# 16x16 base blocks spread through DRAM, two tile visits a turn, and first operands left in place

### What is the reference?

```python
q = silu(causal_dwconv(x @ Wq)); k = silu(causal_dwconv(x @ Wk)) * DK**-0.5; v = silu(causal_dwconv(x @ Wv))
alpha = sigmoid(x @ Wa + ba); beta = sigmoid(x @ Wb + bb)
def step(S, inps):                       # scanned over the 2048 tokens, per batch and head
    qt, kt, vt, at, bt = inps
    err = einsum('bhvk,bhk->bhv', S, kt) - vt
    S = at * S - bt * (err outer kt)
    return S, einsum('bhvk,bhk->bhv', S, qt)
o = (layernorm over a head of o) * ln_w + ln_b
out = (o * sigmoid(x @ Wg)) @ Wo
# with xn = layernorm(x): result = x + attention(xn) + experts(xn)   (16 experts, top 4, 512 tokens)
```

### What was edited?

The blocks solved on GpSimd are 16x16 in place of 8x8 (15 columns of two operations in place of 7), so one doubling on TensorE goes away. Spreading the compact blocks over the partitions, which one float32 matmul of 256 columns did from VectorE's Lx, is done by two stores to DRAM and one load of 4 KB for each partition. The remaining small matmuls are placed in two visits in place of four; a group's inverse is built over one more turn, and the projections run four groups ahead in place of three. The diagonal blocks are copied by ScalarE and masked on GpSimd. The first chunk of a head, whose state is zero, omits its products with S, and the last chunk of a head omits its state update. `prepare` leaves the first group's x parts in SBUF and loads and splits head 0's weights there, and its last turn puts the gates ahead of the down products. The loop over heads is unrolled three times.

```diff
-SB = 8
+SB = 16
-LEVELS = [8, 16]
+UNROLL = 3
-VISIT_AT = {9: 0, 15: 1, 28: 2, 34: 3}
-SOLVE_AT = {34: (0, 2), 36: (2, 4), 0: (4, 6), 2: (6, 7)}
+VISIT_AT = {20: 0, 1: 1}
+SOLVE_AT = {37: (0, 1), 0: (1, 4), 1: (4, 6), 4: (6, 9), 7: (9, 11), 9: (11, 14), 11: (14, 15)}
...
+        x0 = (sb("x0_hi", [P, KC, GT], F32R), sb("x0_lo", [P, KC, GT], F32R))
+        w_raw = sb("w_raw", [P, 4, KC, D])
+        w_cut = (sb("w_hi", [P, 4, KC, D], F32R), sb("w_lo", [P, 4, KC, D], F32R))
...
@@ prepare: the sync, scalar and GpSimd engines
+            for i in range(4):
+                sp.dma_start(w_raw[:, i], weights[i][:, 0:D].rearrange("(k p) n -> p k n", p=P)).then_inc(w_loaded, 16)
...
+                act.activation(w_hi[:, i], w_raw[:, i], ACT.Copy).then_inc(w_hi_done, 1)
...
+                pool.tensor_tensor(w_lo[:, i], w_raw[:, i], w_hi[:, i].bitcast(F32), ALU.subtract).then_inc(w_lo_done, 1)
...
@@ heads: the turns
-            turn(eng, -1, 1, False, False, False, True, False)
-            turn(eng, -1, 2, False, False, True, True, False)
-            turn(eng, -1, 3, False, True, True, True, False)
+            turn(eng, -1, 0, 8, False, False, False, False, True, False)
+            turn(eng, -1, 1, 9, False, False, False, True, True, False)
+            turn(eng, -1, 2, 10, False, False, True, True, True, False)
+            turn(eng, -1, 3, 11, False, True, True, True, True, False)
...
@@ heads: sync
+            def spread(hh, g, d):
+                at = counter(hh, g)
+                for half in range(2):
+                    if half == 0:
+                        sp.wait_ge(lc_done, at(1, d + 1))
+                    sp.dma_start(base_d[:, half], Lc[:].rearrange("p c t -> p (c t)")).then_inc(base_stored, 16)
+                sp.wait_ge(base_stored, at(32, d + 1))
+                row = SB * G * SB
+                sp.dma_start(Lb[:].rearrange("p i c t -> p (i c t)"),
+                             bass.AP(base_d.tensor, 0, [[row, P // 8], [0, 8], [1, row]])).then_inc(base_loaded, 16)
...
@@ heads: GpSimd
-                            pool.tensor_tensor(prods[:, :, i + 1:], Lb[:, :, i + 1:, i],
+                            pool.tensor_tensor(prods[:, :, i + 1:], Lb[:, i, :, i + 1:],
...
+                    if proj and s == LC_AT:
+                        pool.wait_ge(diag_done, at(4, 5))
+                        pool.tensor_tensor(diag, diag, same_c[:]..., ALU.mult).then_inc(masked, 1)
+                        pool.tensor_tensor(Lc[:], diag[:, :, 0:SB], diag[:, :, SB:TB], ALU.add).then_inc(lc_done, 1)
...
@@ heads: vector and scalar
-                        for q in range(P // TB):
-                            dve.tensor_tensor(diag[quad(q)], LT[...], same_c[...], ALU.mult).then_inc(diag_done, 1)
-                        dve.tensor_reduce(Lc[:], diag[:]..., mybir.AxisListType.X, ALU.add).then_inc(lc_done, 1)
-                        dve.tensor_tensor(Lx[:], Lc[:]..., sel[:]..., ALU.mult).then_inc(lx_done, 1)
+                        for q in range(P // TB):
+                            act.activation(diag[quad(q)], LT[quad(q), g, :, quad(q)], ACT.Copy).then_inc(diag_done, 1)
-                        act.activation(Lb[:].rearrange("p c t i -> p (c t i)"), TR[:, 0:G * SB * SB], ACT.Copy)
...
@@ heads: tensor, a visit
-                    if inv:
+                    if inv if v == 0 else mid:
                         for c in range(G):
                             for q in range(P // TB):
                                 w = WL[quad(q), c * TB:(c + 1) * TB]
-                                if v in (0, 2):
+                                if v == 0:
...
+                    if late if v == 0 else chain:      # the products of blocks of 64
...
@@ heads: tensor, the chain
-                    if r == 0:
+                    first, final = g == 0 and c == 0, g == 3 and c == 3
+                    if r == 0 and not first:
...
-                    if proj and s == BASE_AT:
-                        pe.wait_ge(lx_done, at(1, 4))
-                        pe.matmul(TR[:, 0:G * SB * SB], same[:], Lx[:].rearrange("p c t i -> p (c t i)"),
-                                  start=True, stop=True).then_inc(spread_done, 1)
```

More of the change, by code:

```diff
@@ L274, in _ @@
                 store(j)
+            wait(sp, xn_done, END * TT)
+            load_expert(2 * END + 1)
+            load_x(END)
+            store(END)
             wait(sp, xT_stored, NG * 32)
@@ L314, in _, with turn @@
             cut_low(0, 0)
-            def turn(j, group=True):
+            def turn(j, group=True, final=False):
                 for q in range(2):
@@ L323, in turn @@
                             .then_inc(h_lo_done, 1)
-                    cut_low(e + 1, 1 - q)
+                        if final and q == 1 and m < 2:
+                            low(j, (2 * m, 2 * m + 1))
+                    if not (final and q == 1):
+                        cut_low(e + 1, 1 - q)
                     if group and q == 0:
                         deviation(j)
-                    if group and q == 1:
+                    if group and q == 1 and not final:
                         low(j, range(TT))
             turn(0, group=False)
-            with pool.Fori(1, E // 2) as j:
+            with pool.Fori(1, END) as j:
                 turn(j)
+            wait(pool, w_hi_done, 4)
+            for i in range(4):
+                pool.tensor_tensor(w_lo[:, i], w_raw[:, i], w_hi[:, i].bitcast(F32), ALU.subtract).then_inc(w_lo_done, 1)
+            turn(END, final=True)
         @block.vector
@@ L420, in turn @@
                         normalise(j)
-                    if group and q == 1:
+                    if group and q == 1 and not final:
                         gammas(j)
             turn(0, group=False)
-            with dve.Fori(1, E // 2) as j:
+            with dve.Fori(1, END) as j:
                 turn(j)
+            turn(END, final=True)
         @block.scalar
@@ L475, in turn @@
                             take(j, (2 * m, 2 * m + 1))
-                    cut_high(e + 1, 1 - q)
+                    if not (final and q == 1):
+                        cut_high(e + 1, 1 - q)
                     if group and q == 1:
@@ L481, in _ @@
             turn(0, group=False)
-            with act.Fori(1, E // 2) as j:
+            with act.Fori(1, END) as j:
                 turn(j)
+            wait(act, w_loaded, 64)
+            for i in range(4):
+                act.activation(w_hi[:, i], w_raw[:, i], ACT.Copy).then_inc(w_hi_done, 1)
+            turn(END, final=True)
         @block.tensor
@@ L533, in turn @@
                             turn_tiles(j, (2 * m, 2 * m + 1))
+                    if final and q == 1:
+                        gates(j)
                     wait(pe, dn_hi_done, e + 1)
@@ L552, in turn, with heads @@
                                 last.then_inc(down_done, 1)
-                    if group and q == 1:
+                    if group and q == 1 and not final:
                         gates(j)
             turn(0, group=False)
-            with pe.Fori(1, E // 2) as j:
+            with pe.Fori(1, END) as j:
                 turn(j)
-def heads(nc, bank, ident, pow_half, xT_hi_d, xT_lo_d, gates_d, oT_d, weights, taps, ln_w, ln_b):
+            turn(END, final=True)
+def heads(nc, bank, ident, pow_half, xT_hi_d, xT_lo_d, gates_d, base_d, oT_d, x0, w_raw, w_cut, weights, taps, ln_w, ln_b):
     NPROJ = len(weights)
@@ L736, in half, with cut_head @@
             return c // 2
-        def has_next(hh):
-            return not isinstance(hh, int) or 0 <= hh < NH - 1
+        def cut_head(hh, g):
+            ahead = hh + (2 if g == 3 else 1)
+            if not isinstance(ahead, int):
+                return ahead
+            return ahead if 1 <= ahead < NH else None
         def row_loads(hh, g):
@@ L797, in turn @@
                     load_scale(*after)
+                if x_next is not None:
+                    sp.wait_ge(proj_done, NPROJ * ((H - 1) * GROUPS + x_next + 1))
+                    load_x(1, x_next)
                 if not (isinstance(hh, int) and later[0] >= NH):
-                    sp.wait_ge(diag_b_done, at(1, 4))
+                    sp.wait_ge(diag_b_done, at(1, 5))
                     load_beta(*later)
-                    sp.wait_ge(decay_done, at(1, 4))
+                    sp.wait_ge(decay_done, at(1, 5))
                     load_alpha(*later)
+                if not (isinstance(hh, int) and hh == NH - 1):
+                    spread(hh, g, 4)
+                if g == 1 and after_next:
+                    h2 = (hh + 2) & (H - 1)
+                    h2 = fixed(sp, h2, H - 1)
+                    for i in range(NPROJ):
+                        sp.wait_ge(wlo_done, hh * NPROJ + (i + 1))
+                        load_w(i, h2)
+                    sp.wait_ge(tap_copied, hh + 2)
+                    load_tap(h2)
                 if not (isinstance(hh, int) and hh == 0 and g == 0):
@@ L809, in turn @@
```

(119 more changed lines are left out.)

475 lines of the change are left out of this document (217 added, 258 removed).

### What does the profiler show before the change?

The page is one execution under the profiler, slowest core; times in us unless marked ns, Lnnn a source line. Parts: engine busy times, 40 slices in busy tenths (PEclk is TensorE's granted clock), DMA queues, the critical chain, the costliest instruction groups (busy, mean ns, idle before and its releaser), DMA issues. The chain is left out here.

```text
span 3923.5 us, 119759 instructions
## 1 busy us (share of the span) xinstructions
PE 3769.9 (96%) x41088; PEld 3063.9 (78%) x41088; DVE 2704.0 (69%) x6942; ACT 2204.4 (56%) x6016; POOL 1281.8 (33%) x2594
## 2 busy tenths in 40 slices
PE   7999889999999999999999999999999999987999
PEld 5777668888888888888788888888888888866887
DVE  3444458878788777788777778777887878863222
ACT  3433356666666666666666666666666666652111
POOL 3434433333333333333333333333333333320000
PEclk9999989999999999999999999999999999988999
DMA  3343341111111211111321111111111211215443
GB/s 134 111 147 141 117 128 45 51 45 47 45 45 48 55 50 46 45 48 48 90 88 46 45 48 48 45 48 45 47 49 45 48 45 45 50 24 163 144 146 109
DMA packets 371786, 275.67 MB, mean 70 GB/s; under 512 B 153457, under 2 KB 284529, under 8 KB 369361
## 3 DMA queue, kind: packets, MB, share of 16 engines
q1 hardware_dynamic: 368848, 261.29, 23.5%
q0 software_dynamic: 2560, 8.39, 0.6%
HBM read 209.85 MB, written 59.77 MB: 69 GB/s over the span
## 5 line engine op out<-in xcount | busy, mean ns | idle before, releaser
L1084 DVE SCALAR_TENSOR_TENSOR conv<-bank,tap,conv 128x512 f32<-128x512 f32 x1152 | 857.6, 744 | 79.3 <-ACT conv L1233 56.4
L1295 PE MATMUL bank<-hx_hi,w_hi 128*128 128x512 f32 x2048 | 874.2, 427 | 35.2 <-POOL w_lo L913 24.0
L1295 PE MATMUL bank<-hx_hi,w_lo 128*128 128x512 f32 x2048 | 899.4, 439 | 0.0
L1295 PE MATMUL bank<-hx_lo,w_hi 128*128 128x512 f32 x2048 | 881.5, 430 | 0.0
L1295 PEld LDWEIGHTS bank<-hx_hi,w_hi 128*128 128x128 f32 x2048 | 391.3, 191 | 71.7 <-issue 49.0
L1295 PEld LDWEIGHTS bank<-hx_lo,w_hi 128*128 128x128 f32 x2048 | 389.0, 190 | 50.7
L931 POOL TENSOR_TENSOR prods<-Lb,Tc 128x28 f32<-128x28 f32 (+6 forms) x896 | 203.6, 227 | 683.6 <-ACT Lb L1219 621.2
L1295 PEld LDWEIGHTS bank<-hx_hi,w_lo 128*128 128x128 f32 x2048 | 389.9, 190 | 40.1
L965 POOL TENSOR_TENSOR oG<-oT,gT 128x512 f32<-128x512 f32 x128 | 163.7, 1279 | 721.7 <-ACT oT L1254 721.7
L1037 DVE SCALAR_TENSOR_TENSOR S<-S,gamma,bank 128x128 f32<-128x128 f32 x480 | 163.6, 341 | 203.9 <-PE bank L1376 191.7
L1207 ACT ACTIVATE Wc<-bank 128x128 f32<-128x128 f32 x512 | 141.4, 276 | 242.4 <-PE bank L1367 242.3
(11 more groups left out here) (156 smaller groups left out, 8836.3 us busy)
## 6 DMA issues: line engine op xcount, KB each, us to landing
gamma<-gamma_d SPq DMA_DIRECT2D x128, 258.0 KB, 3.4
alpha<-alpha_d SPq DMA_DIRECT2D x128, 256.0 KB, 3.1
oT_d<-oG SPq DMA_DIRECT2D x128, 256.0 KB, 2.4
o_raw<-oT_d SPq DMA_DIRECT2D x32, 1024.0 KB, 6.8
gu_raw<-in_gate_up SPq DMA_DIRECT2D x17, 1408.0 KB, 6.3
dn_raw<-in_down SPq DMA_DIRECT2D x17, 512.0 KB, 4.5
x_in<-in_x SPq DMA_DIRECT2D x8, 1024.0 KB, 9.3
w_raw<-in_Wk SPq DMA_DIRECT2D x32, 256.0 KB, 3.6
```

Of the source, the lines that this page charges most:

```text
L1084: dve.scalar_tensor_tensor(out=conv[i][:, to], in0=PJ[PJ_OF[(g + 3) % 4][i]][:], scalar=tap[:, i, j + 1:j + 2], in1=conv[i][:, to], op0=AL ...
L1295: last = pe.matmul(dst, a[:, i, k], b[:, k, cols], start=(j == 0), stop=(j == 3 * KC - 1))
```

### What were the times without the change?

| what | value |
|---|---|
| time, median of 3 runs | 3923.45 us (3923.33 to 3930.25) |
| time of the profiled execution | 3925.09 us, span 3923.5 us |
| mean granted clock of TensorE | 0.986 |
| TensorE busy | 96% of the span, 41088 matmuls |
| VectorE, ScalarE, GpSimd busy | 69%, 56%, 33% |
| from 2000 to 3000 us: TensorE, VectorE, ScalarE, GpSimd busy | 983, 795, 648, 353 us |
| TensorE waiting for VectorE's Lx at line 1434, all turns | 33.6 us in 128 waits |
| GpSimd's solving operations, lines 931 and 938 | 14 in a turn, one each 0.29 to 0.33 us |
| window 3540 to 3560 us (end of `heads`) | TensorE busy 2.77 of 20 us |

### What was predicted before the run?

TensorE was taken to bound the turns: 23.1 to about 20.8 us over 124 turns (285 us), plus 25 at entry, minus 7 for pipelining, about 303 us (3620); 15 us for waits gave 3635 us, 8 in 10 between 3595 and 3710.

### Did it help?

New time over old: 0.953, so faster.

The kernel after takes 3740.55 us (median of 4 runs, 3737.92 to 3744.07) against 3923.95 us of the kernel before on the same chip: a ratio of 0.953, 95% interval 0.9513 to 0.9546. It is faster by 4.7%, 183 us; forecast were 288 us, and the time lies above the forecast range.

The account below looks back on a forecast made before the run.

Parts of the forecast that it names:

- the one on the other engines: Per turn: VectorE loses some 2.5 of 18.4 us, ScalarE gains about 1, GpSimd reaches about 14.5; all under 20.8.
- the 15 us allowed for new waits: Whole kernel: 15 us added for new short waits, since 38 steps now pass in less time.
- the skipped products of the chain: Chain on TensorE: products omitted in a head save some 0.8 us a head, 0.2 a turn.
- The spreading matmul: Each turn on TensorE: removing this matmul saves about 0.97 us, the 0.26 us wait for Lx included.
- two sets of small products with their switches: Each turn on TensorE: two of four sets of 32 products and two of four switches go, about 1.15 us.
- Operands left in place: Entry of the stage, where TensorE works 16.11 of 40 us: returns about 25 us.
- The deeper pipeline: Ends of the pipeline: one full turn becomes a filling and a draining one, some 30 us for 23, plus 7.
- The way to the other side that was named: DRAM trip and 30 GpSimd operations hold visits: turn over 23.5 us, about 3960 us; given little, slower overall 0.03.

### Why was the prediction right in its direction and wrong in its size?

The direction and its cause were right: TensorE sets the turns, and the change takes work from it. The shortest turn fell from 23.09 to 21.13 us, 1.96 us, of which 0.18 us was a wait for VectorE. That is the main cause of the measured outcome: over 124 turns it would be 243 us, of which 48 were lost again, so the mean turn fell by 1.57 us (23.44 to 21.87), 195 us. With 64 small instructions a turn sent again the kernel took 3774.61 us and with a float32 product of 256 columns put back 3766.48 us, 34 and 26 us more than the 3740.55 of the changed kernel. In the shortest turn they cost 0.44 and 0.35 us, so together they account for 0.79 of the 1.96 us.

The step that failed is the one on the other engines, that they all stay under 20.8 us a turn (ScalarE gaining about 1 us, GpSimd going from 8.2 to about 14.5) and so do not matter, and with it the 15 us allowed for new waits. The busy times were near: in the middle of the kernel VectorE has 15.9 us a turn, ScalarE 16.0, GpSimd 13.5. The conclusion was not. Here an engine that was busy three quarters of a turn had no slack at one step. Before the copy to Wc, which the next product on TensorE reads, ScalarE now runs the diagonal copies (1.30 us), moved there from VectorE, and the MT copies (0.94 us) without a gap; four times a head a weight split of 0.63 us comes on top, and one of 1.28 us on GpSimd, whose solve then ends after its result is wanted. The kernel before had the same splits, and TensorE waited there only 3.6 us in all for Wc. In the changed kernel TensorE waits at the border of each head for Wc, for the inverse T and for its blocks (Tnb): the turns there take 22.55 and 22.1 us. Instead of 2.3 us a turn the change gave 1.57, 90 us less over the turns, where 15 had been allowed.

How some 90 us come together: the shortest turn fell by 1.96 us where the work taken from it was put at 2.12, 20 us; the skipped products of the chain, put at 0.2 us a turn, showed nothing, 25 us; and the turns other than the shortest lost 0.39 us a turn on average against it, the 48 us above. The unrolling gave some 22 us that were not forecast, so the borders of the heads took about 70 us.

What the runs attribute of it: with the splits cut to a strip of 32 columns on both engines the kernel took 3702.92 us, 38 us less, and with ScalarE's alone 3711.04 us, 29 less. With 8 of the 15 columns of the solve it took 3706.19 us, 34 less, but only 19 of these are in the turns; 15 come from a shorter filling of the pipeline. With all of that and one diagonal copy in place of four the two border turns came down to 21.30 and 21.07 us, so most of what they have above the shortest turn is the load of these two engines. What the diagonal copies cost by themselves is not shown. With the splits at other steps the time hardly moved (3732.80 us), so it is the amount there and not the steps, as far as others were tried. That VectorE stood for 2.3 us a head at the copy of the taps did not matter (3736.95 us without that wait). The gains of the single runs were not shown to add up, since the run with everything made lighter met a new collision and took 3696.89 us.

The other terms:

- The spreading matmul at 0.97 us and two sets of small products with their switches at 1.15 us: 2.12 forecast, 1.96 measured. The sum was near, but its parts were not as read. One more such product costs 0.35 us where a visit's switch is paid anyway, and 32 more tile instructions 0.22 us and not 0.38. What is left of the 1.96, some 1.2 us, would be the wait for VectorE and the passages into and out of float32 work; no run put those back.
- Skipped chain products, 0.8 us a head or 0.2 us a turn: they fall in the turn from the fourth to the next head's first, which waits for T. They gained nothing that can be seen. Even with ScalarE and GpSimd made lighter that turn lasts 21.07 us, of which TensorE waits 0.13, so its work is only 0.2 us under the shortest turn's 21.13.
- Operands left in place, about 25 us: 23.9 us at the first projection, right.
- The deeper pipeline, 7 us: it costs 31 us, 12.7 in filling and 18.7 after the last projection, so this term was 24 us too small. The filling is long because the longer solve stands in it: with 8 of 15 columns it took 78.9 us in place of 94.0, less than the 81.3 before the change. Part may also be the order of loads: at the start of the stage ScalarE waited 20.3 us, the last 8.6 of them from the issue of a small norm vector, behind 2 MB of x, to its landing. Whether the small vectors first would give that back was not tried.
- Not forecast: unrolling. Before, the turn with the edge of the loop lasted about 1.1 us longer than the others, in each head; after, it is 1.2 us longer than the same turn without an edge, in each third head: some 0.18 us a turn less. No run separates it from the rest of the change.
- The way to the other side that was named, GpSimd and the trip through DRAM holding every turn, did not come in the undisturbed turns: there GpSimd waits 1.2 to 1.5 us for the load of the blocks before it can start a solve, and the solve's result is still early enough. At the borders, where a weight split comes on top on GpSimd, it is not, and that is GpSimd's part of the miss.

The Trainium skill, Perfetto Trace Analysis, section Identifying the Most-Contended Engine, says that for Vector, Scalar and GpSimd the occupancy is a fair measure of how near they are to their limit. For this kernel the traces differ: ScalarE at about 73% of a turn reached TensorE with 0.50 us out of a split of 0.63 us.

### What carries over to other kernels?

When work moves off the engine that sets the time, check the receiving engines step by step and not by their busy share: find the operation that the bounding engine waits for next and add up what stands in the queue ahead of it, in the fullest turn and not the average one. Take the length of a turn from all turns of the trace, kind by kind (fill, border, loop edge), since a single turn near the middle was 0.3 us short of the mean before and 0.6 us after. Divide what a run gained by stage before giving it to a cause: of the 34 us that a shorter solve gave, 15 were in the filling. And when an experiment makes one engine lighter, look at what its earlier finish sets off before its time is read as an answer.

### What did the runs show of the hardware?

- The same `tensor_scalar` of 128x128 float32 on VectorE takes 0.335 us when GpSimd does nothing beside it, and 0.72 us (76 times) or 1.13 us (25 times of 408, in the middle of the kernel before) beside a GpSimd product of 128x512 that takes 1.18 us. Less work on ScalarE brought the two together more often, and that kernel was 43 us slower than the changed one. The Trainium skill, SBUF — State Buffer, section Who interferes with whom, says that such a VectorE instruction in a two-port mode and GpSimd exclude each other for a whole instruction; the durations of this case agree.
- Small products of 32x32 have a marginal cost well under their share of a visit: 32 more instructions in a visit that holds 56 already added 0.22 us, while the first 32 take 0.38 us.
- The edge of a loop has no fixed price. The turn with the edge lasted about 1.1 us longer than the others before the change, and 0.7 to 1.6 us, 1.2 on average, at the nine edges of the changed kernel. With ScalarE and GpSimd made lighter it was 0.1 us longer at five of the nine edges and 3.2 to 3.7 us at the other four, where TensorE stood 1.7 to 2.2 us for nothing that the profile shows. The Trainium skill, Runtime: NRT & Kernel Launch, section Instruction fetch mechanics, says that a taken branch to a page outside the window stalls for a fetch; no run here tells whether that is what these edges cost.
